# First experts of a transformer block: 128-slot tiles and weights split once per expert

## The edit

Tiles have 128 slots, 23 of them, and the tile loops are written out (no hardware loop). Slots are now stationary in the first layer and up to 512 weight columns move; the hidden values come out with slots on the partitions and are transposed by TensorE, in two halves, before the second layer. Weights are split once per expert into a ring of three: SyncE loads an expert into its place in `w_lo`, the rounded part goes to `w_hi`, and the rest is subtracted in place. Experts 0 to 2 are loaded before the routing is known, rounded by ScalarE, and their rests made by VectorE (0 and 1) and GpSimd (2). For experts 3 to 7 GpSimd issues transfers that load the same weights again from DRAM and cast them to float32r, and then makes the rests. TensorE loads the tile's place in the ring and the number of experts that must be ready into registers, waits for it, and addresses the weights by the register. The zeros of `x_slots` come from an input and are written in the first stage. The packing of the weights on the host follows the new order.

```diff
+                sp.wait_ge(ctx_in, 16)
+                sp.dma_start(k.x_slots.rearrange("(p r) c -> p (r c)", p=P), io["zeros"].rearrange("(p r) c -> p (r c)", p=P))\
+                    .then_inc(k.slots_clear, 16)
...
 E0, FF0 = 8, 896
 FB = FF0 // P
+SLOTS = P
+TILES = 2 * T // SLOTS + E0 - 1
 PACK = 4 * P + C
-RING = 4
-SLOTS = 256
-SG = SLOTS // P
-TILES = 2 * T // SLOTS + E0 - 1
+UPS = [min(C, FF0 - C * q) for q in range(-(-FF0 // C))]
+UP_AT = [2 * CB * C * q for q in range(len(UPS))]
+DOWN_AT = 2 * CB * FF0
+PACK0 = DOWN_AT + FB * C
+PIECES = [(UP_AT[q], UP_AT[q] + 2 * CB * UPS[q]) for q in range(len(UPS))] + [(DOWN_AT, DOWN_AT + 4 * C), (DOWN_AT + 4 * C, PACK0)]
+HELD = 3
+HALVES = [(0, 4), (4, FB)]
...
+        w_hi, w_lo = m.sb("c_w_hi", [P, HELD * PACK0], f32r), m.sb("c_w_lo", [P, HELD * PACK0], f32r)
+        h2T = w_hi[:, PACK0 * (HELD - 1):PACK0 * (HELD - 1) + B * C].bitcast(fp32).rearrange("p (b c) -> p b c", b=B)
+        xs = [m.sb(f"xs{i}", [P, C]) for i in range(2)]
+        xT_hi = [m.sb(f"xT_hi{i}", [P, CB, P], f32r) for i in range(2)]
+        xT_lo = [m.sb(f"xT_lo{i}", [P, CB, P], f32r) for i in range(2)]
+        silu = [m.sb(f"silu{i}", [P, C]) for i in range(2)]
+        hid = m.sb("hid", [P, FF0])
+        hT_hi, hT_lo = m.sb("hidT_hi", [P, FB, P], f32r), m.sb("hidT_lo", [P, FB, P], f32r)
+        ys = [m.sb(f"ys{i}", [P, C]) for i in range(2)]
...
+        UQ = len(UPS)
+        NP = len(PIECES)
+        def piece(tile, e, i):
+            at = PACK0 * (e % HELD)
+            return tile[:, at + PIECES[i][0]:at + PIECES[i][1]]
+        def round_piece(eng_copy, e, i):
+            return eng_copy(piece(w_hi, e, i), piece(w_lo, e, i).bitcast(fp32))
+        def rest_piece(eng, e, i):
+            return eng.tensor_tensor(piece(w_lo, e, i), piece(w_lo, e, i).bitcast(fp32), piece(w_hi, e, i).bitcast(fp32), ALU.subtract)
         with nc.Block() as block:
+            def load_w(eng, e):
+                for i, (lo, hi) in enumerate(PIECES):
+                    eng.dma_start(piece(w_lo, e, i).bitcast(fp32), io["pack0"][e, :, lo:hi]).then_inc(w_in[e % HELD][i], 16)
+            def load_x(eng, j):
+                wait_past(eng, xT_made, j - 1)
+                eng.dma_start(xs[j % 2][:, :], x_slots[SLOTS * j:SLOTS * (j + 1), :]).then_inc(xs_in[j % 2], 16)
...
+                for e in range(E0):
+                    if e == HELD:
+                        sp.wait_ge(end_set, 1)
                         sp.wait_ge(sent, 16 * 2 * B)
-                        load_x(j, par)
-                def load_x(j, par):
-                    wait_past(sp, xT_made, j - 1)
-                    sp.dma_start(xs[par][:, :, :], x_slots[bass.ds(j * SLOTS, SLOTS), :].rearrange("(r p) c -> p r c", p=P)).then_inc(xs_in[par], 16)
-                tiles(sp, load)
+                        for j in range(2):
+                            load_x(sp, j)
+                    if e >= HELD:
+                        freed = sp.value_load(end[0:1, e - HELD:e - HELD + 1], min_val=1, max_val=TILES)
+                        sp.wait_ge(tile_done, freed)
+                    load_w(sp, e)
...
+                def round_w(e):
+                    for i in range(NP):
+                        act.wait_ge(w_in[e][i], 16)
+                        round_piece(lambda out, x: act.activation(out, x, ACT.Copy), e, i).then_inc(hi0_done, 1)
...
+                round_w(1)
+                round_w(2)
+                def round_x(j):
+                    act.wait_ge(xT_made, j + 1)
+                    act.activation(xT_hi[j % 2][:, :, :], xT_ps[:, 0:CB, :], ACT.Copy).then_inc(xT_hi_done, 1)
+                def gate(j, q):
+                    n = UQ * j + q
+                    act.wait_ge(gu_made, n + 1)
+                    wait_past(act, hid_done, n - 1)
+                    act.activation(silu[n % 2][:, 0:UPS[q]], gu_ps[q][:, :, :].rearrange("p r s -> p (r s)")[:, 0:UPS[q]], ACT.Silu)\
+                        .then_inc(silu_done, 1)
+                def round_hidden(j, h):
+                    lo, hi = HALVES[h]
+                    act.wait_ge(hT_made, 2 * j + h + 1)
+                    act.activation(hT_hi[:, lo:hi, :], hT_ps[h][:, 0:hi - lo, :], ACT.Copy).then_inc(hT_hi_done, 1)
+                def store(j):
+                    act.wait_ge(tile_done, j + 1)
+                    wait_past(act, stored[j % 2], 16 * (j // 2))
+                    act.activation(ys[j % 2][:, :], y_ps, ACT.Copy).then_inc(y_out, 1)
+                    act.wait_ge(y_out, j + 1)
+                    act.dma_start(y_slots[SLOTS * j:SLOTS * (j + 1), :], ys[j % 2][:, :]).then_inc(stored[j % 2], 16)
+                round_x(0)
+                load_x(act, 2)
+                for j in range(TILES):
+                    gate(j, 0)
+                    if j:
+                        round_hidden(j - 1, 1)
+                    gate(j, 1)
+                    if j + 1 < TILES:
+                        round_x(j + 1)
+                        if j + 3 < TILES:
+                            load_x(act, j + 3)
+                    gate(j, 2)
+                    if j:
+                        store(j - 1)
+                    round_hidden(j, 0)
+                    gate(j, 3)
+                round_hidden(TILES - 1, 1)
+                store(TILES - 1)
...
+                def turn(j):
+                    pe.wait_ge(xs_in[j % 2], 16 * (j // 2 + 1))
                     wait_past(pe, xT_lo_done, j)
+                    for c in range(CB):
+                        t = pe.transpose(xT_ps[:, c, :], xs[j % 2][:, P * c:P * (c + 1)], k.ident[:, :])
                     t.then_inc(xT_made, 1)
+                def up(j, q, at):
+                    n = UQ * j + q
+                    if q == 0:
                         pe.wait_ge(xT_lo_done, j + 1)
+                    wait_past(pe, hid_done, n - UQ + 1)
+                    out = gu_ps[q][:, :, :].rearrange("p r s -> p (r s)")[:, 0:2 * UPS[q]]
+                    for c in range(CB):
+                        cols = bass.ds(at + UP_AT[q] + 2 * UPS[q] * c, 2 * UPS[q])
+                        t = products(pe, out, (xT_hi[j % 2][:, c, :], xT_lo[j % 2][:, c, :]), (w_hi[:, cols], w_lo[:, cols]),
+                                     c == 0, c == CB - 1)
                     t.then_inc(gu_made, 1)
+                def turn_hidden(j, h):
+                    lo, hi = HALVES[h]
+                    pe.wait_ge(hid_done, UQ * j + 2 * (h + 1))
+                    wait_past(pe, hT_lo_done, 2 * j + h - 1)
+                    for f in range(lo, hi):
+                        t = pe.transpose(hT_ps[h][:, f - lo, :], hid[:, P * f:P * (f + 1)], k.ident[:, :])
+                    t.then_inc(hT_made, 1)
+                def down(j, h, at):
+                    pe.wait_ge(hT_lo_done, 2 * j + h + 1)
+                    if h == 0:
+                        wait_past(pe, y_out, j)
+                    for f in range(*HALVES[h]):
+                        cols = bass.ds(at + DOWN_AT + C * f, C)
+                        t = products(pe, y_ps, (hT_hi[:, f, :], hT_lo[:, f, :]), (w_hi[:, cols], w_lo[:, cols]), f == 0, f == FB - 1)
+                    if h == 1:
+                        t.then_inc(tile_done, 1)
+                turn(0)
+                pe.wait_ge(base_set, 1)
+                before_at = None
+                for j in range(TILES):
+                    at = pe.value_load(base[0:1, j:j + 1], min_val=0, max_val=PACK0 * (HELD - 1))
+                    held_by = pe.value_load(need[0:1, j:j + 1], min_val=1, max_val=E0)
+                    pe.wait_ge(w_ready, held_by)
+                    up(j, 0, at)
+                    if j:
+                        turn_hidden(j - 1, 1)
+                    up(j, 1, at)
+                    if j:
+                        down(j - 1, 0, before_at)
+                    if j + 1 < TILES:
+                        turn(j + 1)
+                    up(j, 2, at)
+                    if j:
+                        down(j - 1, 1, before_at)
+                    turn_hidden(j, 0)
+                    up(j, 3, at)
+                    before_at = at
+                turn_hidden(TILES - 1, 1)
+                down(TILES - 1, 0, before_at)
+                down(TILES - 1, 1, before_at)
...
-                def split_w(j, par):
-                    for f in range(FB):
-                        pool.wait_ge(w_hi_done, FB * j + f + 1)
-                        low(pool, w_lo[f][:, 0:4 * P], w[f][:, 0:4 * P], w_hi[f][:, 0:4 * P]).then_inc(w13_lo_done, 1)
-                tiles(pool, split_w)
+                for i in range(NP):
+                    pool.wait_ge(hi0_done, 2 * NP + i + 1)
+                    if i == NP - 1:
+                        pool.wait_ge(w_ready, 2)
+                    t = rest_piece(pool, 2, i)
+                t.then_inc(w_ready, 1)
+                for e in range(HELD, E0):
+                    for i, (lo, hi) in enumerate(PIECES):
```

(173 more changed lines are left out.)

55 lines of the change are left out of this document (8 added, 47 removed).

## The program it belongs to

```python
h = rmsnorm(x, ff_ln_w)
ht = h.reshape(-1, Dx)                      # 1024 tokens x 256
logits = ht @ gate_w                        # 8 experts
top_vals, top_idx = jax.lax.top_k(logits, 2)
gates = jax.nn.softmax(top_vals, axis=-1)
out = jnp.zeros_like(ht)
for e in range(8):
    we = jnp.sum(gates * (top_idx == e), axis=-1)
    ye = jax.nn.silu(ht @ w1[e]) * (ht @ w3[e]) @ w2[e]
    out = out + we[:, None] * ye
```

## Baseline

| what | value |
|---|---|
| time, median of 3 runs (lowest, highest) | 1004.22 us (992.9, 1005.26) |
| the profiled execution's time | 1003.06 us |
| its span in the trace | 1001.2 us |
| PE busy | 839.4 us (84%) |
| DVE busy | 646.2 us (65%) |
| POOL busy | 451.9 us (45%) |
| ACT busy | 434.8 us (43%) |
| moved by DMA | 79.84 MB |

### Its profile

One profiled execution on the slowest core, in us unless ns is written; L12 is line 12 of the kernel. 1 busy time (PEld: TensorE's weight loads), 2 busy tenths in 40 slices (PEclk: granted clock), 3 DMA queues, 4 the chain that ended last, 5 costly groups with the idle time before them and its releaser, 6 DMA issues. The chain is left out here.

```text
span 1001.2 us, 16842 instructions
## 1 busy us (share of the span) xinstructions
PE 839.4 (84%) x5243; PEld 718.6 (72%) x5259; DVE 646.2 (65%) x1261; ACT 434.8 (43%) x1098; POOL 451.9 (45%) x383
## 2 busy tenths in 40 slices
PE   5915899999996169999999980599759799999996
PEld 3414788888885169999999980377558677777775
DVE  7775566655654449999999976678757633433333
ACT  7333555555561135555555531488724122212210
POOL 0005744433433556656665537555261644444442
PEclk9957999999997569999999995599959799999999
DMA  4004000000004446767767613000011111111101
GB/s 176 0 19 145 1 2 1 0 0 0 0 1 188 174 138 205 218 200 220 210 204 219 204 62 112 1 1 0 1 57 56 37 56 37 55 44 48 55 0 43
DMA packets 40455, 79.84 MB, mean 80 GB/s; under 512 B 5984, under 2 KB 20448, under 8 KB 40416
## 3 DMA queue, kind: packets, MB, share of 16 engines
q1 hardware_dynamic: 33968, 70.57, 22.7%
q10 hardware_dynamic: 4912, 4.59, 1.3%
q0 software_dynamic: 1536, 4.20, 1.2%
HBM read 68.33 MB, written 11.01 MB: 79 GB/s over the span
## 5 line engine op out<-in xcount | busy, mean ns | idle before, releaser
L85 POOL TENSOR_TENSOR c_w_lo<-c_w,c_w_hi 128x512 fp32r<-128x512 f32 x105 | 139.9, 1333 | 97.6 <-ACT c_w_hi L963 96.6
L85 POOL TENSOR_TENSOR e_h_lo<-e_hid,e_h_hi 128x512 fp32r<-128x512 f32 x48 | 64.7, 1348 | 136.2 <-DVE e_h_hi L1986 136.2
L92 PE MATMUL gu_ps<-xT_hi,c_w_hi 128*128 128x256 f32 x420 | 121.3, 289 | 1.4 <-DVE xT_lo L85 1.4
L93 PE MATMUL gu_ps<-xT_lo,c_w_hi 128*128 128x256 f32 x420 | 119.9, 286 | 0.0
L94 PE MATMUL gu_ps<-xT_hi,c_w_lo 128*128 128x256 f32 x420 | 119.9, 286 | 0.0
L85 DVE TENSOR_TENSOR c_w_lo<-c_w,c_w_hi 128x256 fp32r<-128x256 f32 x105 | 100.6, 958 | 3.2 <-ACT c_w_hi L963 3.2
L1979 DVE TENSOR_TENSOR e_gated<-e_ring,e_silu 128x512 f32<-128x512 f32 x40 | 27.7, 692 | 113.7 <-PE e_ring L94 113.7
L963 ACT ACTIVATE c_w_hi<-c_w 128x768 fp32r<-128x768 f32 x105 | 88.0, 840 | 9.1 <-ACT ys L972 9.1
L1763 ACT ACTIVATE e_silu<-e_ring 128x512 f32<-128x512 f32 x40 | 24.0, 599 | 152.0 <-PE e_ring L94 152.0
L92 PEld LDWEIGHTS gu_ps<-xT_hi,c_w_hi 128*128 128x128 f32 x420 | 81.8, 195 | 1.8 <-DVE xT_lo L85 1.8
L93 PEld LDWEIGHTS gu_ps<-xT_lo,c_w_hi 128*128 128x128 f32 x420 | 81.9, 195 | 0.0
(11 more groups left out here) (314 smaller groups left out, 2443.8 us busy)
## 6 DMA issues: line engine op xcount, KB each, us to landing
c_w<-in_pack SPq DMA_DIRECT2D x105, 384.0 KB, 3.4
pack<-in_pack SPq DMA_DIRECT2D x24, 448.0 KB, 3.3
x_slots<-zeros SPq DMA_DIRECT2D x4, 960.0 KB, 7.9
xs<-x_slots SPq DMA_DIRECT2D x15, 256.0 KB, 3.2
y_slots<-ys ACTq DMA_DIRECT2D x15, 256.0 KB, 3.4
w_stage<-in_wo SPq DMA_DIRECT2D x4, 512.0 KB, 3.9
x<-in_x SPq DMA_DIRECT2D x2, 512.0 KB, 5.0
a_stage<-in_wq SPq DMA_DIRECT2D x2, 512.0 KB, 8.6
```

Source lines behind the costliest of these rows:

```text
L85: return eng.tensor_tensor(out, x, high.bitcast(fp32), ALU.subtract)
L92: pe.matmul(out, sh, mh, start=first, stop=False, skip_group_check=True)
L93: pe.matmul(out, sh, ml, start=False, stop=False, skip_group_check=True)
```

## Timing with the edit

The edit saved 3.6% of the run time.

The changed kernel takes 966.83 us (median of 4 runs, 965.25 to 968.64) against 1004.02 us before (992.9 to 1005.26): a ratio of 0.9644, with a 95% interval of 0.9588 to 0.9699. It is faster by 3.6%, or 37 us. The profiled execution took 968.64 us, with a span of 967.0 us.

What follows compares the result with a forecast made beforehand. The prediction took TensorE to set the pace where the change acts: 23 tiles at 8.5 us, 195 us for 234, less about 2 us returned in the tail, gave 967 us; 8 us for register loads made 975 us, range 953 to 1,010.

Steps and rivals of the forecast that it cites:

- the sum: TensorE in the expert stage: fifteen old tiles 234 us, 23 new ones 195 us, about 2 us returned in the tail; ideal 967 us.
- TensorE sets the pace: Where the change acts, TensorE bounds the time; a tile goes from 15.6 us to 8.5 us.
- about 2 us of tail: At the stage's end, hidden transposes precede the last products, which returns about 2 us of the gain.
- the gain of 39 us: On TensorE over all tiles, fewer padded rows and wider products give back 39 us.
- The estimate of 0.12 us for a transpose: On TensorE, each transpose is charged 0.12 us, like a 256-column product; a new tile has nine.
- Weights keep up, tight: GpSimd's casting transfers and subtractions: estimated 20 us per expert against about 2.5 tiles or 21 us; small experts would stall TensorE.
- The first tile starts no earlier: Before the first tile: its start gains nothing, since the scatter of tokens is unchanged.
- Two register loads on TensorE's queue: Two loaded registers per tile and matmul operands addressed by register: charged 0.35 us per tile, 8 us.
- the other side: Each load stalls TensorE 1 us and weights wait: 46 + 15 us on 967, so 1,028 us; slower by over 2%: 0.11.

## Afterwards

### Why the prediction was right: the sum held, one charge was too much

The main cause of the gain: TensorE set the pace of the first experts before and after, and the change has it work through 2,944 slots instead of 3,840. From the first product of the first tile to the last product the stage fell from 236.1 to 197.6 us in the two profiled executions. With 30 small tiles, so 3,840 slots again, the changed kernel took 1024.69 us, above the 1004 us of the kernel before: the new form is not faster per slot, but 20 us slower over the stage (an estimate from the distances between starts puts this down to the transposes of the hidden values), and the seven tiles less give back 59 us.

Two other parts of the change do not gain by themselves, but the gain needs both:

- Slots stationary, weights moving. With 128-slot tiles in the old form, where the weights are stationary and the 128 slots move, the kernel took 1293.93 us, with TensorE at a granted clock of 0.50 (1.2 GHz) through the stage. As many steps with 256 slots moving took 1125.08 us at 1.00 (2.4 GHz), each measured once, and no engine but TensorE was near its limit in the slow one (VectorE 27.54 us of 50). The new form moves 256 or 512 weight columns in each of its weight products although the tile is small.
- Weights split once. With the weights loaded and split again for every small tile, by ScalarE, GpSimd and VectorE as before, the new form took 999.29 us, as long as the kernel before (ratio 0.999, 0.9935 to 1.0044). The stage took 234.5 us there. TensorE waited 29.3 us for hidden values, which ScalarE and VectorE made late behind the rounding and the rests; the rounding itself waited 42.1 us for weight transfers. GpSimd was nearly full besides, with 10.06 us of subtractions per tile against the 8.44 us that a tile takes in the changed kernel, but TensorE never waited for it.

The steps of the prediction, one by one:

- TensorE sets the pace, and the sum from the distances between starts gives 8.5 us a tile and 195 us for 23, with about 2 us of tail. Right: a tile took 8.44 us, and the stage 197.6 us with its first microseconds at the low clock and its tail. The prediction put the gain of 39 us down to fewer padded rows and wider products; by its own distances the wider products are about 4 us of it. The estimate of 0.12 us for a transpose held: 8.44 less 18 products at 0.23 us and 27 at 0.12 us leaves about 1.06 us for nine.
- Weights keep up, tight: 20 us of GpSimd per expert against 21 us. Right in outcome, for another reason: from one expert's casting transfers to the next one's GpSimd took 16.8 us (438.14 to 454.92 us), and TensorE never waited for weights. What was tight is a path that the prediction did not price, from the issue of an expert's transfers into a place of the ring that has come free, through their landing, to its last rest: 25.5 us for expert 4 (412.74 to 438.19 us), done 0.8 us before its first tile. The experts had two or three tiles each, and no run of small ones came.
- The first tile starts no earlier, since the scatter is unchanged. It started 3.1 us later. The sixteen issues of the scatter took 24.3 us instead of 20.3 us, because VectorE makes the rests of experts 0 and 1 beside them: without these an issue took 985 ns instead of 1,232, and the first tile started at 360.78 us instead of 363.76. In the time of the whole kernel this is less than the runs resolve (966.0 against 966.8 us).
- Two register loads on TensorE's queue cost 0.35 us a tile, 8 us. This is the step that failed, and it is as large as the miss from 975 to 966.8 us: 21 of the 22 seams between tiles are 0.12 us, as inside a tile, and the first is 0.47 us, so one pair costs next to nothing. It hides; it is not free. A load takes 0.30 us, the second starts 0.65 us after the first, and from the third tile on both are done about 1.1 us before the tile's first matmul starts. With the pair doubled the kernel took 986.57 us, 19.7 us more, and the seam opened to 0.88 us. The price feared for the other side, about 1 us per load, was high, but the danger was real: one more pair gives back more than half of the gain.
- Without the charge the sum gives 967 us, and 966.83 us was measured. That this agrees to a fraction of a microsecond is luck: the later start and the rest of the kernel took 4.3 us of the gain in the profiled executions, and the runs of the kernel before spread over 12 us.

The Trainium skill says of SBUF ("SBUF — State Buffer", section "Who interferes with whom") that a VectorE instruction with two inputs in SBUF contends with a GpSimd instruction that reads SBUF, and infers that a `tensor_tensor` does not hold up GpSimd's writing of descriptors. The runs here agree with the first part (the indirect issue reads its list of slots, and went from 985 to 1,232 ns beside such subtractions); they do not separate reading from writing.

### What to carry to other kernels

Find the engine whose matmuls or instructions follow each other without a gap, take the distance between two starts for the price, and multiply it by what the change leaves to do: here the stage came out at 197.6 us for 195 and a tail, and what missed was a charge for something not yet seen. When a smaller tile is to save padding, ask two things first: does the moving side of the products stay wide, and does work that is done per tile (loading, splitting) still fit under the shorter tile; either of the two, lost, took the whole gain with it. Work on the pacing engine's own queue, such as a register load, should be priced by the gap that it opens, and doubling it shows how much cover is left.

### What had not been expected

- In the old form with 128 slots the granted clock stayed at 0.50 for the whole stage of more than 500 us, though the profile shows TensorE busy in 50.00 of 50 us. Products of 128 columns then start 0.21 us apart, as far as the 256-column ones of the second layer there (501.91 and 502.12 us) and as those of the kernel before in its first microseconds at the low clock (361.25 and 361.46 us). The Trainium skill ("TensorE: Matmul & The Clock Gate", section "Back-to-back issue gap") says that in a stream of weight loads and matmuls both set the distance, which fits: halving the moving columns did not halve it.
- GpSimd's subtraction of 1024 columns took 2.39 us in the changed kernel and 2.92 us where the weights were split for every tile and VectorE made rests in the same stretch; the six there with no such rest beside them took 2.34 us. One of 512 columns took about 1.3 us in both. In the kernel before it was VectorE that lost: its subtraction of 256 columns took 0.42 us with none of GpSimd's beside it, and 0.96 us on average.
- The casting transfers cost little: 0.54 us of GpSimd per issue (mean), and 7.2 us to landing for 512 KB (median), beside 6.8 us for the plain transfers of the same weights.
